# A GNN layer on one core: code tables of the next group turned at pair 3, tensor work taken off GpSimd, chunk rows stored later

## The chip, the cores and the metric

One core of one Trainium2 chip runs the whole layer as a single program. Five engines have queues of their own: PE (TensorE), DVE (VectorE), ACT (ScalarE), POOL (GpSimd) and SP (SyncE, which only issues transfers here). The metric is the device time of one execution in microseconds, the median of three.

## The reference

```
h   = relu(layernorm(x))                      # x: 6250 x 128
agg = segment_sum(h[src] @ W_msg.T, dst)      # 200000 edges, dst sorted
agg = agg / max(deg, 1)
o   = relu(h @ W_self.T + b_self + agg)
out = x + layernorm(o) * gamma + beta
```

The edges are sorted by `dst`, most of them at low nodes; `src` is random.

## The kernel before, in words

The 6250 nodes lie in 49 tiles of 128 (`NT`). The 200000 edges are cut into 1600 chunks of 125. Two neighbouring destination nodes are a window; a chunk is worked once for every window that it touches, and each such visit is a step. 120 steps are a group, and there are 40 groups, the last one short (five pairs). The kernel gathers no node rows. For each step it builds from one-hots the count of edges from each source node into the two nodes of the window, writes these counts as a column pair of `slab`, and multiplies the whole `h` by `slab`.

**Start.** SP loads `dst`, `src` and `x`. ACT and DVE pack each chunk into a row of 313 words: destinations, and for each source its tile number, the high part and the low part of its place in the tile. Tile and low part are quotients rounded to integers: ACT scales (`tile_f`, `low_f`, L553, L554), DVE adds and subtracts a large constant (`round_tiles` L727, `round_lows` L732), and `pack_parts` (L738, L740) takes the remainders. The first 240 rows go to `chunk_head` in HBM (L564), all rows to `chunk_rows` (L565), both from ACT's queue. DVE and PE find the chunk and the window of each step; POOL gathers the rows of groups 0 and 1 from `chunk_head` (L407), and those of later groups from `chunk_rows`. SP then stores `cont_rows`, waits for both gathers, and loads `same_win`, the bias, `gamma` and `beta`, and fills `agg_rows` with zeros.

**Layer norm of x.** It goes by five batches of ten tiles (`BT`, `NB`): statistics and shifts on DVE (`first_stats`, `first_shifts`), the square root on ACT (`first_std`), the scaled relu on ACT tile by tile (`tile_ln`, L494); batch 3 alone is scaled and shifted by two tensor operations on POOL (`normalize`) and clipped by ACT (`relu_x`). The result is split into an f16 high part on ACT (`high_part`, L499) and an f16 low part on POOL (`low_part`, L436). PE needs the low part of a batch (`lo_ready`) from the products of group 0 on.

**A group.** ACT turns gathered destinations into codes (`make_slots`, after the slab copy of pair 1). PE turns the codes and the source parts (`turn`, after pair 6) into `p_misc`, and ACT copies them, doubled, into `tabs` (`turn_codes`, L484, after the slab copy of pair 7). From `tabs` DVE builds the digit one-hots of the whole group (`digits`: `high_oh` L872, `low_oh` L874) and then, in six steps of two pairs each, `oh_pairs` (L886) and `oh_cell` (L889), in a ring of four buffers. A pair is ten steps: PE counts it (`counts`, ten matmuls, L1021) into one half of `p_cnt`, ACT copies it to `slab` (L611), and PE may count into that half again when the copy is done. Between the counts of group g, PE does the 98 products of group g - 1 (`products`, L1031). DVE scans the sums (`join`), PE multiplies by `W_msg` (`rows_of`, L1052), ACT scales by the inverse degree (`scale_rows`), POOL scatters the rows to `agg_rows` (L415). The order of each engine's instructions is written out by hand with `if u == ...` and `if b == ...`; semaphores tie the engines together.

**Side work of the groups.** POOL's `group(g)` waits for the tabs of group g, gathers the rows of group g + 2, and scatters group g - 3. Groups 3 to 15 also compute `h @ W_self.T + b_self` two tiles at a time (`turn_h` at pairs 1 and 8, `self_of` at 3 and 10, with ACT's `copy_ht` and `copy_self`); these share the bank `p_misc` with the code tables. In groups 4 to 8 POOL adds `beta` to a batch of `x` (`add_beta`, L441). DVE splits the bias into three bf16 parts (`split_bias`) in group 1. From about group 17 on, finished output tiles are loaded, normalized and stored, ten batches of four tiles spread over the groups (`add_self`, `out_stats`, `out_shifts`, `scale_out` on DVE; `relu_o`, `out_std`, `out_ln` on ACT), and the last nine tiles after the last group.

Of the kernel before, what the change touches and what calls it, by code (L numbers as in the profile page):

```python
# [20 lines left out]
def build_layer(nc, x, src, dst, w_msg, w_self, b_self, gamma, beta, out):  # L21
# [93 lines left out]
    tile_f = edges(1, F32)  # L115
    low_f = h_hi[0:CP].rearrange("p t d -> p (t d)").bitcast(F32)[:, 0:CI * EC].rearrange("p (i e) -> p i e", i=CI)
    tile_r = h_lo[0:CP].rearrange("p t d -> p (t d)").bitcast(F32)[:, 0:CI * EC].rearrange("p (i e) -> p i e", i=CI)
    low_r = oh_pairs[0:CP].rearrange("p r s c -> p (r s c)").bitcast(F32)[:, 0:CI * EC].rearrange("p (i e) -> p i e", i=CI)
# [102 lines left out]
    tiles_f = sem("tiles_f")  # L221
    tiles_r = sem("tiles_r")
    lows_f = sem("lows_f")
    lows_r = sem("lows_r")
# [20 lines left out]
    scaled_x = sem("scaled_x")  # L245
    shifted_x = sem("shifted_x")
# [83 lines left out]
    with nc.Block() as block:  # L330
# [3 lines left out]
        def _(sp):  # L334
# [6 lines left out]
            for b in range(NB):  # L341
                if b == NB - 1:
                    sp.wait_ge(padded, 1)
                for p, t, part in node_tiles(x, b * BT, KB[b]):
                    sp.dma_start(x_f32[p, b * BT + t.start:b * BT + t.stop, :], part).then_inc(x_landed[b], 16)
            sp.dma_start(w_in[:, 0, :], w_msg).then_inc(w_landed, 16)
            sp.dma_start(w_in[:, 1, :], w_self).then_inc(w_landed, 16)

            sp.wait_ge(cont_turned, 1)
            sp.dma_start(cont_rows, cont_t[:, :]).then_inc(cont_stored, 16)  # L350
            sp.wait_ge(gathered[0], 16)
            sp.wait_ge(gathered[1], 16)
            sp.wait_ge(cont_stored, 16)
            sp.dma_start(same_win[:, :], cont_rows.rearrange("(a g) k -> a (g k)", a=1).to_broadcast([128, NG * G])).then_inc(same_landed, 16)
            sp.dma_start(bias_in[:, :], b_self.rearrange("(a d) -> a d", a=1).to_broadcast([3, D])).then_inc(bias_landed, 16)
# [34 lines left out]
        def _(gp):  # L390
# [35 lines left out]
            def normalize(b):  # L426
                t = slice(b * BT, b * BT + KB[b])
                gp.wait_ge(shift_ready, b + 1)
                gp.tensor_tensor(h_f32[:, t, :], x_f32[:, t, :], rstd[:, t].unsqueeze(2).to_broadcast([NP, KB[b], D]), ALU.mult).then_inc(scaled_x, 1)
                gp.wait_ge(scaled_x, 1)  # L430
                gp.tensor_tensor(h_f32[:, t, :], h_f32[:, t, :], shift[:, t].unsqueeze(2).to_broadcast([NP, KB[b], D]), ALU.add).then_inc(shifted_x, 1)

            def low_part(b):
                t = slice(b * BT, b * BT + KB[b])
                gp.wait_ge(hi_ready, b + 1)
                gp.tensor_tensor(h_lo[:, t, :], h_f32[:, t, :], h_hi[:, t, :], ALU.subtract).then_inc(lo_ready, 1)  # L436

            def add_beta(b):
                t = slice(b * BT, b * BT + KB[b])
                gp.wait_ge(h_ready, b * BT + KB[b])  # L440
                gp.tensor_tensor(x_f32[:, t, :], x_f32[:, t, :], beta_bc[:, :].unsqueeze(1).to_broadcast([NP, KB[b], D]), ALU.add).then_inc(xb_ready, 1)  # L441

# [10 lines left out]
            gp.wait_ge(nodes_ready, 1)  # L453
            gp.wait_ge(zeroed, landed(0, NT))
            gp.wait_ge(vec_landed, 32)
            group(1)
            low_part(3)
            low_part(4)
# [10 lines left out]
        def _(act):  # L469
# [26 lines left out]
            def high_part(b):  # L496
                t = slice(b * BT, b * BT + KB[b])
                act.wait_ge(h_ready, b * BT + KB[b])
                act.activation(h_hi[:, t, :], h_f32[:, t, :], ACT.Copy).then_inc(hi_ready, 1)  # L499

            def relu_x(b):
                t = slice(b * BT, b * BT + KB[b])
                act.wait_ge(shifted_x, 1)
                act.activation(h_f32[:, t, :], h_f32[:, t, :], ACT.Relu).then_inc(h_ready, KB[b])
# [45 lines left out]
            for h in range(2):  # L550
                i = slice(h * CH, (h + 1) * CH)
                act.wait_ge(src_landed[h], 16)
                act.activation(tile_f[:, i, :], src_in[:, i, :], ACT.Copy, scale=1.0 / NP, bias=-(NP - 1) / 2.0 / NP).then_inc(tiles_f, 1)  # L553
                act.activation(low_f[:, i, :], src_in[:, i, :], ACT.Copy, scale=1.0 / LOW, bias=-(LOW - 1) / 2.0 / LOW).then_inc(lows_f, 1)  # L554
            for h in range(2):
                i = slice(h * CH, (h + 1) * CH)
                act.wait_ge(tiles_r, h + 1)
                act.activation(packed_h[:, i, 2, :], tile_r[:, i, :], ACT.Copy, scale=1.0 / SLOT_STEP).then_inc(packed_tiles, 1)
# [17 lines left out]
            tile_ln(1, 0, KB[1])  # L576
            high_part(1)

            def first_group(u):
                if u == 0:  # L580
                    first_std(2)
                if 1 <= u < 6:
                    tile_ln(2, 2 * (u - 1), 2)
                if u == 2:
                    first_std(3)
                if u == 6:
                    high_part(2)
                    first_std(4)
                if u == 10:
                    relu_x(3)  # L590
                    high_part(3)

            def second_group(u):
                if u < -(-KB[4] // 2):
                    tile_ln(4, 2 * u, min(2, KB[4] - 2 * u))
                if u == 5:
                    high_part(4)
                if u == 3:
                    act.wait_ge(w_turned, 1)
                    act.activation(wm_t[:, :], p_out[:, 0:D], ACT.Copy, scale=1.0 / HSCALE).then_inc(w_ready, 1)  # L600
                    act.activation(ws_t[:, :], p_out[:, D:2 * D], ACT.Copy, scale=1.0 / HSCALE).then_inc(w_ready, 1)

            def group(g, pairs=PPG):
                par = g % 2
                for u in range(pairs):
# [7 lines left out]
                    if u == 1 and g + 1 < NG:  # L613
# [5 lines left out]
                    if u == 7 and g + 1 < NG:  # L619
# [4 lines left out]
                    if 0 <= n < len(self_batches) and u in (2, 9):  # L624
                        copy_ht(n)
                    if 0 <= n < len(self_batches) and u in (4, 11):
# [23 lines left out]
        def _(v):  # L650
# [73 lines left out]
            def round_tiles(h):  # L724
                i = slice(h * CH, (h + 1) * CH)
                v.wait_ge(tiles_f, h + 1)
                v.tensor_scalar(tile_r[:, i, :], tile_f[:, i, :], MAGIC, MAGIC, ALU.add, ALU.subtract).then_inc(tiles_r, 1)  # L727

            def round_lows(h):
                i = slice(h * CH, (h + 1) * CH)  # L730
                v.wait_ge(lows_f, h + 1)
                v.tensor_scalar(low_r[:, i, :], low_f[:, i, :], MAGIC, MAGIC, ALU.add, ALU.subtract).then_inc(lows_r, 1)  # L732

            def pack_parts(h):
                i = slice(h * CH, (h + 1) * CH)
                v.wait_ge(tiles_r, h + 1)
                v.wait_ge(lows_r, h + 1)
# [400 lines left out]
```

## Time and profile before

| | us |
|---|---|
| median of three runs | 831.05 |
| lowest, highest | 826.26, 831.25 |
| the profiled execution | 834.91 |
| its span, first to last instruction | 833.1 |

| engine | busy us | share of the span |
|---|---|---|
| PE | 719.7 | 86% |
| DVE | 735.0 | 88% |
| ACT | 599.9 | 72% |
| POOL | 142.5 | 17% |

The mean granted clock of TensorE was 0.982 of full speed. A share is a mean over stages: DVE is nearly full in the late groups and PE in the middle ones, while in the first 40 us both mostly wait. To see which engine sets the time of a stage, one takes the windows of that stage and the wait table, not the shares.

### The profile page before, as it was taken

Reading aid. Unit: us, or ns where it says so; the run is one execution under the profiler, and the core shown is the slowest. Engines: PE = TensorE matmul, PEld = TensorE weight load, DVE = VectorE, ACT = ScalarE, POOL = GpSimd, SP = SyncE. Lnnn points to the kernel's source line nnn. Section 1 sums busy time; section 2 is a strip of 40 time slices with the busy share of each in tenths; the row PEclk is TensorE's granted clock in tenths of the full one; section 3 lists DMA queues with packets and bytes.
Section 4 is the critical chain, followed back from the end, with each engine's and each line's share of the span. In section 5 each row is a group of like instructions: output and inputs, shape, how many; then the busy total and the mean of one; then the engine's idle time right before and its main releaser. Section 6 shows DMA issues by size and latency. Waiting matters only on the chain.

```text
span 833.1 us, 21913 instructions
## 1 busy us (share of the span) xinstructions
PE 719.7 (86%) x9331; PEld 654.8 (79%) x9331; DVE 735.0 (88%) x1211; ACT 599.9 (72%) x850; POOL 142.5 (17%) x106
## 2 busy tenths in 40 slices
PE   1123799889889999999999999999999999999992
PEld 0113688779779999998998888988888988889881
DVE  6498888889887888888989999999999999999947
ACT  4265777667667777777777878888787878788841
POOL 0134211213121111111111111111111121111010
PEclk9999999999999999999999999999999999999996
DMA  8660000000000000000000100001010101010002
GB/s 226 165 199 8 1 10 17 3 11 12 12 12 12 13 20 12 16 14 13 13 25 20 43 26 27 26 26 46 18 39 13 37 16 46 21 36 26 26 6 72
DMA packets 30939, 28.82 MB, mean 35 GB/s; under 512 B 2428, under 2 KB 28013, under 8 KB 30601
## 3 DMA queue, kind: packets, MB, share of 16 engines
q1 hardware_dynamic: 26864, 15.91, 6.9%
q0 software_dynamic: 3840, 9.22, 3.8%
q10 hardware_dynamic: 140, 2.30, 1.0%
q8 instruction: 74, 1.21, 0.6%
q14 instruction: 21, 0.17, 0.1%
HBM read 15.50 MB, written 13.56 MB: 35 GB/s over the span
## 4 chain that ended last, share of the span: by engine, by line
PE 48%; DVE 37%; issue 7%; ACT 5%; DMA 3%; SPq 0%; POOLq 0%; DVEq 0%; ACTq 0%
PE p_main L1031 26%; PE p_cnt L1021 17%; DVE oh_cell L889 12%; DVE low_oh L874 8%; DVE oh_pairs L886 6%; DVE high_oh L872 4%; ACT tabs L484 3%; PE p_misc L1071 2%; DMA edge_rows<-chunk_head,chunk_of 1%; DVE slot_oh L900 1%; DMA h_f<-in_dst 1%; PE p_degs L1040 1%; DVE sums L838 1%; ACT slab L611 1%; ACT h_f L494 1%
## 5 line engine op out<-in xcount | busy, mean ns | idle before, releaser
L611 ACT ACTIVATE slab<-p_cnt 128x980 f16<-128x980 f32 x473 | 464.1, 990 | 176.4 <-PE p_cnt L1021 172.5
L1031 PE MATMUL p_main<-slab,h_hi 128*128 128x240 f16 (+1 forms) x1960 | 427.2, 266 | 0.8 <-ACT rows L543 0.8
L1031 PE MATMUL p_main<-slab,h_lo 128*128 128x240 f16 (+1 forms) x1960 | 426.5, 266 | 0.0
L1021 PE MATMUL p_cnt<-oh_cell,oh_pairs 125*128 125x98 f16 x4730 | 292.7, 210 | 61.8 <-DVE oh_cell L889 57.0
L1021 PEld LDWEIGHTS p_cnt<-oh_cell,oh_pairs 125*128 125x128 fp8e4 x4730 | 253.3, 99 | 87.2 <-DVE oh_cell L889 73.9
L889 DVE TENSOR_TENSOR oh_cell<-iota_cell,tabs 125x1960 f16<-125x1960 f16 (+1 forms) x237 | 289.9, 1223 | 0.0
L1031 PEld LDWEIGHTS p_main<-slab,h_hi 128*128 128x128 f16 x1960 | 191.9, 98 | 10.1 <-issue 1.0
L886 DVE TENSOR_TENSOR oh_pairs<-high_oh,low_oh 125x1280 uint16<-125x1280 uint16 (+1 forms) x237 | 199.1, 840 | 0.0
L1031 PEld LDWEIGHTS p_main<-slab,h_lo 128*128 128x128 f16 x1960 | 191.8, 98 | 8.8
L407 POOL DMA_INDIRECT edge_rows<-chunk_rows,chunk_of x38 | 57.6, 1515 | 459.7 <-ACT tabs L484 459.5
L874 DVE TENSOR_TENSOR low_oh<-iota_low,tabs 125x1920 fp8e4<-125x1920 f16 x40 | 86.0, 2151 | 0.0
L415 POOL DMA_INDIRECT agg_rows<-rows,row_of x40 | 46.3, 1157 | 157.8 <-ACT rows L543 154.4
L900 DVE TENSOR_SCALAR slot_oh<-tabs 125x120 f16<-125x120 f16 x80 | 14.1, 218 | 50.8 <-ACT tabs L484 50.8
L872 DVE TENSOR_TENSOR high_oh<-iota_high,tabs 125x1920 uint16<-125x1920 f16 x40 | 46.0, 1151 | 0.0
L484 ACT ACTIVATE tabs<-p_misc 125x960 f16<-125x960 f32 x40 | 38.5, 963 | 0.0
L838 DVE TENSOR_TENSOR_SCAN sums<-same_win,sums,p_main 128x120 f32<-128x120 f16 (+1 forms) x78 | 30.9, 432 | 0.0
L1052 PE MATMUL p_main<-wm_t,sums 128*120 128x128 f32 (+1 forms) x160 | 25.2, 281 | 6.2 <-DVE sums L838 6.2
L543 ACT ACTIVATE rows<-p_main,deg_inv 120x128 f32<-120x128 f32 (+1 forms) x80 | 24.7, 365 | 5.1 <-PE p_main L1052 5.1
L1052 PEld LDWEIGHTS p_main<-wm_t,sums 128*120 128x120 f32 (+1 forms) x160 | 21.0, 189 | 6.7 <-DVE sums L838 6.5
L826 DVE TENSOR_TENSOR_SCAN deg_scan<-same_win,deg_scan,p_degs 2x120 f32<-2x120 f16 x39 | 17.5, 449 | 9.6 <-PE p_degs L1040 9.3
L475 ACT ACTIVATE slots_left<-edge_rows,slot_top 120x125 f32<-120x125 f32 x40 | 15.9, 398 | 7.1 <-DMA edge_rows<-chunk_head,chunk_of 7.1
L436 POOL TENSOR_TENSOR h_lo<-h_f,h_hi 128x1280 f16<-128x1280 f32 (+1 forms) x5 | 13.9, 2780 | 39.4 <-ACT h_hi L499 39.4
(154 smaller groups left out, 400.7 us busy)
## 6 DMA issues: line engine op xcount, KB each, us to landing
agg_rows<-zero_row SPq DMA_DIRECT2D x1, 3072.0 KB
x_f<-in_x SPq DMA_DIRECT2D x4, 640.0 KB, 10.9
o_in<-agg_rows SPq DMA_DIRECT2D x10, 256.0 KB, 2.8
out<-o_in SPq DMA_DIRECT2D x10, 256.0 KB, 2.5
chunk_rows<-slab ACTq DMA_DIRECT2D x1, 1956.2 KB
same_win<-cont_rows SPq DMA_DIRECT2D x1, 1200.0 KB, 6.3
h_f<-in_dst SPq DMA_DIRECT2D x1, 781.2 KB
slab<-in_src SPq DMA_DIRECT2D x2, 390.6 KB
```

What stands on the lines that cost most here:

```text
L407: gp.indirect_dma_start(out=edge_rows[:, g % 2, :], out_offset=None, in_=chunk_rows if rows is None else rows, in_offset=bass.IndirectOffs ...
L415: gp.indirect_dma_start(out=agg_rows, out_offset=bass.IndirectOffsetOnAxis(ap=row_of[0:steps, g:g + 1], axis=0), in_=rows[0:steps, g % 2, ...
L484: act.activation(tabs[:, g % 2, :, :, :], p_tabs.unsqueeze(3).to_broadcast([EC, 4, G, 2]), ACT.Copy).then_inc(tabs_ready, 1)
L611: act.activation(slab[:, par, :, u * PS * WIN:(u + 1) * PS * WIN].rearrange("p t (b c) -> p b t c", b=2), p_cnt[:, u % 2, :, 0:US * MC].re ...
L838: last = v.tensor_tensor_scan(sums[:, par, c], same_win[:, g * G:g * G + steps], p_main[:, par, c], 0.0 if g == 0 else sums[:, 1 - par, NC ...
L872: v.tensor_tensor(high_oh[:, :, :, :], iota_high[:, :, :].unsqueeze(1).to_broadcast([EC, G, HIGH, 2]), tabs[:, par, 0, :, :].unsqueeze(2). ...
L874: v.tensor_tensor(low_oh[:, :, :].rearrange("p s (c e) -> p s c e", e=2), iota_low[:, :].rearrange("p (c e) -> p c e", e=2).unsqueeze(1).t ...
L886: v.tensor_tensor(oh_pairs[:, r, 0:steps, :].rearrange("p s (a b) -> p s a b", a=HIGH), high_oh[:, k, :, :].rearrange("p s a e -> p (s a) ...
L889: v.tensor_tensor(oh_cell[:, r, 0:steps, :].rearrange("p s (c e) -> p s c e", e=2), iota_cell[:, :].rearrange("p (c e) -> p c e", e=2).uns ...
L1021: mm = pe.matmul(o, oh_part[:, r, k, :], oh_cell[:, r, k, :].rearrange("p (t r) -> p t r", r=WIN), start=(s == 0), stop=(s == US - 1), ski ...
L1031: mm = pe.matmul(p_main[:, par, 0:cols], (h_hi, h_lo)[part][:, a, :], slab[:, par, a, 0:cols], start=(m == 0), stop=(m == 2 * NT - 1))
L1052: mm = pe.matmul(p_rows[0:steps, g % 2, q, :], sums[:, g % 2, q:steps * WIN:WIN], wm_t[:, :], start=True, stop=True)
```

## The change

Five edits go together.

- **Tabs.** `make_slots` of the next group comes after the slab copy of pair 0 (was 1), `turn` after pair 2 (was 6), the copy into `tabs` after the slab copy of pair 3 (was 7). The first self batch of a group moves from pairs 1 to 4 to pairs 4 to 7, since it shares the bank with the tables.
- **POOL.** It keeps only gathers and scatters. `low_part` goes to DVE, into the steps of groups 0 and 1. Batch 3 is normalized on ACT like the others, by `tile_ln`. `add_beta` goes to DVE, ten pieces of up to five tiles, one in each of groups 4 to 13.
- **Chunk rows.** Their store moves from ACT's queue, right behind the head, to SP's queue behind the wait for the first two gathers. `cont_rows`, the weights and `same_win` now follow it; the bias load moves ahead of it.
- **Rounding.** ACT writes tile and low part as int32, and the four rounding steps of DVE are gone.
- **Order.** `split_bias` runs on DVE ahead of group 0; `tile_ln`, `high_part` and `first_std` are spread anew over the pairs of groups 0 and 1; the weights are copied at pair 10 of group 0 rather than pair 3 of group 1.

The core of the diff:

```diff
+            sp.dma_start(bias_in[:, :], ...).then_inc(bias_landed, 16)
+            sp.wait_ge(gathered[0], 16)
+            sp.wait_ge(gathered[1], 16)
...
+            sp.dma_start(rows_packed, packed[:, :, :]).then_inc(chunks_stored, 16)
+            sp.wait_ge(cont_turned, 1)
+            sp.dma_start(cont_rows, cont_t[:, :]).then_inc(cont_stored, 16)
             sp.dma_start(w_in[:, 0, :], w_msg).then_inc(w_landed, 16)
             sp.dma_start(w_in[:, 1, :], w_self).then_inc(w_landed, 16)
...
             gp.wait_ge(chunks_stored, 16)
-            group(0)
-            low_part(0)
-            low_part(1)
-            low_part(2)
-            normalize(3)
...
-            for g in range(2, NG):
+            for g in range(NG):
+                if g == 3:
+                    gp.wait_ge(nodes_ready, 1)
+                    gp.wait_ge(zeroed, landed(0, NT))
                 group(g)
-                if 4 <= g < 4 + NB:
-                    add_beta(g - 4)
...
-                act.activation(tile_f[:, i, :], src_in[:, i, :], ACT.Copy, ...).then_inc(tiles_f, 1)
+                act.activation(tile_i[:, i, :], src_in[:, i, :], ACT.Copy, ...).then_inc(tiles_i, 1)
...
             def first_group(u):        # ACT, group 0
+                if u < 5:
+                    tile_ln(1, 2 * u, 2)
+                if u == 3:
+                    first_std(2)
+                if u == 5:
+                    high_part(1)
+                if 5 <= u < 10:
+                    tile_ln(2, 2 * (u - 5), 2)
+                if u == 10:
+                    high_part(2)
+                    act.wait_ge(w_turned, 1)
+                if u == 6:
+                    first_std(3)
+                if u == 8:
+                    first_std(4)
+                if u == 11:
+                    tile_ln(3, 0, 4)
             def second_group(u):       # ACT, group 1
+                if u == 0:
+                    tile_ln(3, 4, 3)
+                if u == 1:
+                    tile_ln(3, 7, 3)
+                    high_part(3)
+                if 2 <= u < 5:
+                    tile_ln(4, 3 * (u - 2), 3)
                 if u == 5:
                     high_part(4)
...
-                    if u == 1 and g + 1 < NG:
+                    if u == 0 and g + 1 < NG:
                         make_slots(g + 1)
-                    if u == 7 and g + 1 < NG:
+                    if u == 3 and g + 1 < NG:
                         turn_codes(g + 1)
...
             first_stats(1)             # DVE, ahead of group 0
+            split_bias()
...
             def first_group(b):        # DVE, group 0
+                if b == 0:
+                    first_shifts(1)
+                    first_stats(2)
+                if b == 1:
+                    low_part(0)
+                if b == 2:
+                    first_shifts(2)
+                    first_stats(3)
+                if b == 3:
+                    low_part(1)
+                    first_stats(4)
+                if b == 4:
+                    first_shifts(3)
+                if b == 5:
+                    first_shifts(4)
+                    low_part(2)
...
+                    if g == 1 and b in (0, 2):
+                        low_part(3 + b // 2)
+                    if 4 <= g < 14 and b == 4:
+                        add_beta(g - 4)
...
-                    if u == 6 and g + 1 < NG:
+                    if u == 2 and g + 1 < NG:
                         turn(g + 1)
-                    if 0 <= n < len(self_batches) and u in (1, 8):
+                    if 0 <= n < len(self_batches) and u in (4, 8):
                         turn_h(n)
```

## Rows read from the trace of the kernel before

**Rows 1.** The page, part 4: shares of the span in the chain of waits.
```profile
PE 48%; DVE 37%; issue 7%; ACT 5%; DMA 3%; SPq 0%; POOLq 0%; DVEq 0%; ACTq 0%
```

**Rows 2.** Windows: stretch, its us, busy us (count) of each engine, clock, DMA.
```profile
22.00:38.00 16.00, 2.26 (x9) 1.73 (x9) 8.15 (x55) 1.57 (x5) 2.33 (x2) 1.00 0.60 164
...
70.83:103.48 32.65, 18.28 (x196) 15.78 (x197) 29.49 (x34) 20.00 (x30) 14.20 (x6) 0.95 0.02 5
...
103.48:121.06 17.58, 16.59 (x231) 15.27 (x228) 15.65 (x21) 13.11 (x16) 2.28 (x2) 1.00 0.04 10
...
121.06:139.62 18.56, 18.03 (x242) 16.56 (x239) 15.86 (x21) 13.95 (x21) 2.66 (x2) 1.00 0.04 11
...
139.62:250.50 110.88, 101.31 (x1224) 90.03 (x1222) 94.08 (x105) 73.86 (x107) 27.20 (x15) 0.94 0.04 11
...
269.42:288.34 18.92, 18.92 (x248) 17.37 (x246) 15.93 (x21) 14.60 (x23) 2.54 (x2) 1.00 0.05 14
...
436.00:790.00 354.00, 342.50 (x4601) 313.48 (x4599) 346.67 (x557) 286.70 (x397) 53.88 (x39) 1.00 0.10 29
```

**Rows 3.** Timeline of DVE, group 4: start us, us, engine, line, operation.
```profile
144.88 1.17 DVE L889 TENSOR_TENSOR oh_cell<-iota_cell,tabs 125x1960 f16<-125x1960 f16 x1
145.97 0.88 DVE L886 TENSOR_TENSOR oh_pairs<-high_oh,low_oh 125x1280 uint16<-125x1280 uint16 x1
146.77 4.23 DVE L889 TENSOR_TENSOR oh_cell<-iota_cell,tabs 125x1960 f16<-125x1960 f16 x1
```

**Rows 4.** Timeline of POOL, the same stretch.
```profile
147.04 2.92 POOL L441 TENSOR_TENSOR x_f<-x_f,beta_bc 128x1280 f32<-128x1280 f32 x1
```

**Rows 5.** Waits, 436 to 790: who for whom, us in total, times, longest.
```profile
DVE slot_oh L900 <- ACT tabs L484: 6.3, 12, 1.2
...
PE p_cnt L1021 <- DVE oh_cell L889: 11.5, 20, 1.1
```

**Rows 6.** Waits of PE, 380 to 435.
```profile
PE p_cnt L1021 <- DVE oh_cell L889: 1.6, 3, 0.5
```

**Rows 7.** Timeline of all engines, the start.
```profile
14.57 0.67 DVE L727 TENSOR_SCALAR h_lo<-slab 100x1000 f32<-100x1000 f32 x1
...
21.64 0.60 ACTq L564 DMA_DIRECT2D chunk_head<-slab  x1
...
25.75 2.02 DVE L660 BATCH_NORM_STATS2 stats<-x_f 128x6 f32<-128x128 f32 x10
...
27.52 1.24 POOL L407 DMA_INDIRECT edge_rows<-chunk_head,chunk_of  x1 [24.89 <-issue]
...
40.78 0.35 DVE L900 TENSOR_SCALAR slot_oh<-tabs 125x120 f16<-125x120 f16 x2 [8.33 <-ACT tabs L484]
...
44.30 3.11 DVE L886 TENSOR_TENSOR oh_pairs<-high_oh,low_oh 125x1280 uint16<-125x1280 uint16 x1
...
48.56 1.81 PE L1021 MATMUL p_cnt<-oh_cell,oh_pairs 125*128 125x98 f16 x20 [8.91 <-DVE oh_cell L889]
```

**Rows 8.** Groups by line and shape: busy us, mean ns of one, idle before.
```profile
L494 ACT ACTIVATE h_f<-x_f,shift,rstd 128x128 f32<-128x128 f32 x39 | 16.4, 481 | 5.8 <-DVE shift L674 5.8
...
L499 ACT ACTIVATE h_hi<-h_f 128x1280 f16<-128x1280 f32 x4 | 5.1, 1268 | 0.1
...
L611 ACT ACTIVATE slab<-p_cnt 128x980 f16<-128x980 f32 x473 | 464.1, 990 | 176.4 <-PE p_cnt L1021 172.5
...
L477 ACT ACTIVATE codes<-slots_left,slot_max 120x125 f16<-120x125 f32 x40 | 16.1, 402 | 1.3
...
L807 DVE TENSOR_TENSOR o_in<-o_in,h_f 128x512 f32<-128x512 f32 x10 | 6.6, 658 | 0.4 <-DMA o_in<-agg_rows 0.4
...
L857 DVE TENSOR_TENSOR bias_r<-bias_in,bias 3x128 f32<-3x128 f32 x1 | 0.3, 280 | 0.0
```

**Rows 9.** The tile edge_rows: how long its transfers took to land.
```profile
DMA to landing us min/median/max: 3.3/3.5/10.3
```

**Rows 10.** The page, part 6: KB, and us from issue to landing.
```profile
same_win<-cont_rows SPq DMA_DIRECT2D x1, 1200.0 KB, 6.3
```

More of the change, by code:

```diff
@@ L114, in build_layer @@
     src_in = edges(0, I32)
[L115 to L118, printed above, removed]
+    tile_i = edges(1, I32)
+    low_i = h_hi[0:CP].rearrange("p t d -> p (t d)").bitcast(I32)[:, 0:CI * EC].rearrange("p (i e) -> p i e", i=CI)
     packed = overlay(1, 0, CI * ROW * 4)[0:CP].bitcast(F32).rearrange("p (i w) -> p i w", i=CI)
@@ L220, in build_layer @@
     src_landed = [sem("src_landed0"), sem("src_landed1")]
[L221 to L224, printed above, removed]
+    tiles_i = sem("tiles_i")
+    lows_i = sem("lows_i")
     packed_low = sem("packed_low")
@@ L424, in group @@
                     scatter(g - 3)
[L426 to L441, printed above, removed]
             gp.wait_ge(chunks_ready, 1)
@@ L781, in _, with split_bias @@
             v.tensor_tensor(row_of[:, :], window[:, :], p_misc[0:G, 0:NG], ALU.add).then_inc(nodes_ready, 1)
+            def split_bias():
+                v.wait_ge(bias_landed, 16)
+                own(v.tensor_copy(bias_1[:, :], bias_in[:, :]))
+                own(v.tensor_tensor(bias_r[:, 0, :], bias_in[:, :], bias_1[:, :], ALU.subtract))
+                own(v.tensor_copy(bias_2[:, :], bias_r[:, 0, :]))
+                v.tensor_tensor(bias_r[:, 1, :], bias_r[:, 0, :], bias_2[:, :], ALU.subtract)
+                own(v.tensor_scalar(bias_m[:, :], bias_m[:, :], 0.0, None, ALU.is_equal))
+                own(v.tensor_scalar(bias_s[:, 0, :], bias_in[:, :], bias_m[:, 0:1], None, ALU.mult))
+                own(v.scalar_tensor_tensor(out=bias_s[:, 1, :], in0=bias_r[:, 0, :], scalar=bias_m[:, 1:2], in1=bias_s[:, 0, :], op0=ALU.mult, op1=ALU.add))
+                for r in range(2):
+                    last = v.scalar_tensor_tensor(out=bias_3[:, r, :], in0=bias_r[:, 1, :], scalar=bias_m[:, 2:3], in1=bias_s[:, 1, :], op0=ALU.mult, op1=ALU.add)
+                last.then_inc(bias_ready, 1)
             first_stats(0)
@@ L785, in _, with low_part, add_beta @@
             first_stats(1)
-            def first_group(b):
-                first_shifts(b + 1)
-                if b + 2 < NB:
-                    first_stats(b + 2)
+            split_bias()
+            def low_part(b):
+                t = slice(b * BT, b * BT + KB[b])
+                v.wait_ge(hi_ready, b + 1)
+                v.tensor_tensor(h_lo[:, t, :], h_f32[:, t, :], h_hi[:, t, :], ALU.subtract).then_inc(lo_ready, 1)
+            def add_beta(q):
+                t = slice(5 * q, min(5 * q + 5, NT))
+                if q == 0:
+                    v.wait_ge(vec_landed, 32)
+                    v.wait_ge(h_ready, NT)
+                v.tensor_tensor(x_f32[:, t, :], x_f32[:, t, :], beta_bc[:, :].unsqueeze(1).to_broadcast([NP, t.stop - t.start, D]), ALU.add).then_inc(xb_ready, 1)
+            def first_group(b):
+                if b == 0:
+                    first_shifts(1)
[13 more added lines that the diff above has]
+                    low_part(2)
             def out_stats(j):
```

110 lines of the change are left out of this document (29 added, 81 removed).

## The prediction

> **What bounds the kernel now.** I read the chain of waits first. It is nearly all PE (48%) and DVE (37%), with ACT at 5% and DMA at 3% [rows 1]; so POOL's work can matter only through what it does to those two. Next I cut the span at the starts of the copies into `tabs`, one stretch per group [rows 2]. In 269.42 to 288.34 PE is busy for the whole 18.92 us: there the bound is PE's instruction stream, and DVE with 15.93 has room. Five stretches of the same make, 139.62 to 250.50, take 110.88 us at a granted clock of 0.94, against 5 x 18.92 = 94.6. Their cause is in the timelines: `oh_cell` takes 4.23 us, where an undisturbed one takes 1.17; a plain step of one-hots, from start to start, is 1.09 + 0.80, about 1.85 taken here [rows 3], and POOL's `x_f<-x_f,beta_bc` lies inside it for 2.92 us [rows 4]. From 436 to 790 the wait table has PE waiting 20 times for `oh_cell`, 11.5 us, and DVE 12 times for the `tabs` copy, 6.3 us [rows 5]; from 380 to 435 PE waits 1.6 [rows 6]. That is a ring: pair 6 turns the codes, ACT copies them at pair 7, DVE needs 3.5 us for its digits (40.78 to 44.30) [rows 7] and a one-hot step, and only then can PE open the next group.
>
> **The sum** stands against the profiled execution, 834.9 us (3.9 above the median of the runs, 831.05).
>
> **add_beta off POOL.** Five tensor adds leave POOL, ten of half the size join DVE in groups 4 to 13. Nearest DVE row: 128x512 f32 in 0.66 [rows 8], so 640 columns are 0.8, scaled. 15.9 + 0.8 = 16.7 stays under PE's 18.92, which hides it; without that cover it would cost 10 x 0.8 = 8. Gain 110.9 - 94.6 = **16.3**. Bounds: nothing if the adds collide as badly on DVE, no more than 16.3, since PE fills what is left. I take 16.3, as PE-filled groups of this very form are in the trace.
>
> **Tabs at pair 3.** No instruction is added; turn, copy and `make_slots` move. The ring then has about nine pairs to close in instead of five. What binds next: in 382 to 436 PE, which gets its 1.6 back; in 436 to 790 DVE, busy 346.67 of 354.00 [rows 2]. DVE can lose at most its 6.3 of waiting for tabs, and some of that reappears where PE is the fuller engine: I take **5**, between 0 and 6.3. Groups 2 and 3: PE busy 16.59 of 17.58 and 18.03 of 18.56, so **1.5**. The last group opens without the wait: **0.3**. On ACT the bunching is `make_slots` (2 x 0.40) ahead of the second slab copy and the tabs copy (about the 0.99 of a slab) ahead of the fifth [rows 8]. Behind them stand slab copies that free `p_cnt` two pairs later. Laying them at 0.9 apart against PE's pairs of about 1.4, slab 1 is ready 0.7 before count 3 needs it, and where `turn_h` now waits for the tabs of the next group (pair 4), the tabs come 0.3 before it. So nothing is lost, with little room: that is the rival below. `gather(g+2)` still has over a group for its 3.5 us [rows 9].
>
> **Start, gains.** The four DVE roundings go: the first starts at 14.57, and they keep packing back by 2.4, so the head store leaves at 19.2 in place of 21.64. The ScalarE conversions only change their output type; I cost that at nothing (bounds: none to a second pass, 4 x 1 us). The gather issued at 27.52 took 10.3 to land, others 3.3 to 3.5 [rows 7, 9]; in 22 to 38 the queues moved 164 GB/s [rows 2], chiefly the chunk rows, which now go out behind it. With issue at about 25.1 it lands at 28.6 (30.5 if the x loads hold the head up). From landing (37.82) to `slot_oh` (40.78) were 3.0 us; so tabs at about 31.6. But DVE now splits the bias first: 9 small steps at 0.28 are 2.5 [rows 8], after two `first_stats` of about 3.0 each (ten of its parts are 2.02 [rows 7]); free at 32.5. DVE's digits begin 8.3 earlier than 40.78, and `oh_pairs` at 44.30 no longer takes 3.11 in place of 0.8. First one-hots end at 37.8, about 10.7 earlier than the 48.5 at which PE begins to count [rows 7].
>
> SP's queue: chunk rows at 30.2, some 9 to 12 us for 1.96 MB at 164 to 220 GB/s (the first is the row's; the second leaves the gathers' pauses out) [rows 2], then `cont_rows`, the weights, `same_win` (6.3 to land [rows 10]): there at about 50. `scan_deg(0)` stands in DVE's queue at about 51, with all later one-hots behind it; a miss costs what it is late, up to 4. POOL's `gather(2)`, held by the chunk rows to about 42, is needed at 75. The weights are needed at about 60; the zero fill after them only by group 3.
>
> **Start, losses.** Low parts move from POOL (off everybody's way but for collisions) to DVE: five of 1280 columns at 1.4, scaled from 0.66 for 512: 6.9. Worse, they wait in DVE's queue for ACT's `high_part`, which sits behind slab copies, which need DVE's own earlier one-hots. Group 0 from 37.8: five steps 9.2, statistics 8.7, shifts 1.3, scan 0.4, three low parts 4.2, and waits for ACT 1.7 + 1.0 + 3.5, `low_part(2)` being the last: 67.8. Group 1: digits 3.5, a step 1.85, then `low_part(3)` waits for one count (0.9 of the 1.81 for two [rows 7]), two slabs 1.8, `make_slots` 0.75, six tiles at 0.39 (2.4) and `high_part` 1.27 [rows 8]: 7.2 us; 80.3. Low part and two steps: 85.4. `low_part(4)` needs pairs 2 to 5 on PE and ACT, nine tiles, the tabs copy and 1.2 more: 8.4 if PE runs as in the late groups [rows 2], 11.0 if at half that pace; I take 9.7, 95.1. Then 1.3, scan 0.45, three steps 5.6: DVE opens group 2 at **102.4**. Before, that is the tabs copy at 103.48 [rows 2] plus 1.0, 104.5. So of 10.7 gained, **2.1** is left; I allow -6 to +9, for no row shows a low part on DVE nor these waits.
>
> One choice there can be checked on a page. The stretch 70.83 to 103.48, PE busy 18.28 of 32.65, had a mean granted clock of 0.95, so of 1.2 and 2.4 GHz mostly the upper level was granted [rows 2]. The Trainium skill, "TensorE: Matmul & The Clock Gate" (What's actually happening), says the throttled state is the default and activity releases it; by it the two long waits put all of group 1 at the lower level, and the start would gain 0.8 instead of 2.1; the trace agrees only in part.
>
> Sum: 16.3 + 1.6 + 5 + 1.5 + 0.3 + 2.1 = 26.8. 834.9 - 26.8 = 808.1; from the median 804.3. I forecast **805**.
>
> **Rivals.**
> *A, the start loses:* ACT's share of groups 0 and 1 is longer than laid out, or `same_win` is late. For it: DVE, ACT and PE wait for each other in a circle there. It takes 6 instead of giving 2: 813, at worst 820. Chance 0.17.
> *B, the start keeps its lead:* if PE and ACT run the low-part waits down by half, some 9 us come back: 796. Against: each is a sum of instructions in one queue. 0.08.
> *C, tabs gain nothing:* DVE in 436 to 790 has 346.67 of 354.00; small gaps may fill the rest, and ScalarE's bunching takes the 1.5: 812. 0.10.
> *D, slower:* the slab copies come late. Between slab 0 and 1 stands `make_slots`, and tabs before slab 4; room 0.3 to 0.7 a group. From 0.75 lost in each of 36 groups the whole gain is gone; if both pieces (1.6) were paid in full, 36 x 1.6 = 58, 862; half of it 833 to 840. For it: `p_cnt` has two halves only. Against: the full PE stretches of 18.92 had the same pieces on ACT. 0.05.
> *E, the collisions are not POOL's tensor work:* DVE would be as slow without. For it: POOL also gathers inside these stretches. Against: the two spans fit to 0.3 us [rows 3, 4], and the slow stretches are where the adds are. Then 821. 0.03.
> Forecast 0.57.
>
> **Numbers.** The range holds the forecast with its unknown costs (798 to 812), C and most of A, and leaves out A's end, D, E and part of B: 796 to 817. A measurement here tells 1% from no change, 822.7 and 839.4 being the marks. Faster: forecast, B, C and A less its tail, 0.90; within: E's part, A's tail, D's weak form, 0.06; slower 0.04.
>
> **What would show it.** No `oh_cell` near 4.2; 18.92 in groups 4 to 8; DVE's wait for tabs near nothing after 436, PE waiting under 7 there; first `slot_oh` near 32.5; two long DVE waits for `h_hi` in front of low parts 3 and 4; `slot_oh` of group 2 at 102. PE waiting for ACT's slab in each group would make it wrong (D), a late `scan_deg(0)` is A.

## The result, and the profile after

| | before | after |
|---|---|---|
| median, us | 830.96 (826.26 to 831.25) | **809.29** (808.71 to 809.78) |
| ratio, 95% interval | | 0.9752 (0.9716 to 0.9787) |
| the profiled execution, us | 834.91 | 809.62 |
| its span, us | 833.1 | 807.8 |
| mean granted clock | 0.982 | 0.965 |

The change makes the kernel 2.5% faster. The forecast was 805, the range 796 to 817. The profiled execution of before lay 4 above its median, so its span gives 25.3 us where the medians give 21.7; the ledger below is made of the two spans. The two mean clocks can't be set side by side: up to 89.4 the windows of before show 1.00, though PE's matmuls run there at the pace of the lower level (see "The granted clock" below).

The chain of waits of the changed kernel, shares of the span by engine, against [rows 1]:

```profile
PE 50%; DVE 32%; ACT 11%; issue 5%; DMA 1%; SPq 0%; POOLq 0%; DVEq 0%
```

DVE's share fell by 5 points and ACT's rose by 6: where the time now hangs on ACT is told with experiments 4 and 5. A ledger says where the 25 us came from. It takes the start of the first slab copy of a group (the row of ACT's `slab<-p_cnt` that opens it) in both kernels:

| up to the opening of group | before | after | lead | gained in this part | forecast |
|---|---|---|---|---|---|
| 0 | 54.03 | 39.16 | 14.9 | 14.9 | |
| 1 | 87.09 | 74.00 | 13.1 | -1.8 | |
| 2 | 110.64 | 109.71 | 0.9 | -12.2; start in all 0.9 | 2.1 |
| 4 | 147.14 | 145.41 | 1.7 | 0.8 | 1.5 |
| 9 | 258.02 | 239.58 | 18.4 | 16.7 | 16.3 |
| 16 | 389.70 | 369.96 | 19.7 | 1.3 | 0 |
| 20 | 460.18 | 437.46 | 22.7 | 3.0 | 1.6 |
| 39 | 796.57 | 771.04 | 25.5 | 2.8 | 5 |

Windows of the changed kernel (stretch, its us, then busy us and count of PE, PE's weight loads, DVE, ACT and POOL, then granted clock, DMA share and GB/s), cut at `tabs` copies as in [rows 2]; they begin at the copies for groups 1, 2, 4, 10, 21 and 22:

```profile
47.84:90.28 42.44, 16.79 (x156) 13.64 (x154) 25.76 (x68) 27.42 (x51) 1.08 (x1) 0.56 0.31 95
90.28:114.38 24.10, 17.68 (x219) 15.78 (x217) 18.00 (x23) 15.17 (x20) 1.08 (x1) 0.86 0.03 8
...
131.26:225.42 94.16, 94.16 (x1224) 86.14 (x1222) 81.34 (x110) 73.47 (x107) 30.26 (x10) 1.00 0.05 13
244.25:263.09 18.84, 18.84 (x249) 17.24 (x246) 16.42 (x23) 14.70 (x23) 6.13 (x2) 1.00 0.05 14
...
442.13:460.11 17.98, 17.10 (x235) 15.64 (x232) 17.62 (x33) 14.94 (x23) 4.26 (x2) 1.00 0.11 30
460.11:477.38 17.27, 17.09 (x235) 15.64 (x232) 17.22 (x25) 13.97 (x21) 2.67 (x2) 1.00 0.10 30
```

Five groups of the middle now take 94.16 us instead of 110.88, with PE busy for all of it: 18.83 a group, a little under the 18.92 of the best groups before. Of the 16.7 us, 9.6 are four waits of PE that are gone. The other 7.2 are PE itself: its 1224 matmuls took 101.31 us before [rows 2] and 94.16 now, mostly because after each of the four waits it ran at the lower of its two clock levels for a while (granted clock 0.94 over the stretch, 1.00 now). The counts of one pair, 0.61 us at the upper level, took before, right behind the first of these waits:

```profile
151.06 1.00 PE L1021 MATMUL p_cnt<-oh_cell,oh_pairs 125*128 125x98 f16 x10 [2.47 <-DVE oh_cell L889]
```

The last two lines of the windows are a pair of late groups: in the first, which also finishes an output batch, neither PE nor DVE is full, and that is where the forecast of 5 was missed. The first two are the start, where PE is busy for 34 of 67 us.

DVE's timeline in the start (start us, us, engine, line, operation, in brackets idle time before it and what ended it), against [rows 7]:

```profile
14.80 1.19 DVE L703 SCALAR_TENSOR_TENSOR slab<-slab,h_hi 100x1000 f16<-100x1000 int32 x1
...
32.65 0.33 DVE L888 TENSOR_SCALAR slot_oh<-tabs 125x120 f16<-125x120 f16 x2
...
51.25 0.39 DVE L828 TENSOR_TENSOR_SCAN deg_scan<-same_win,p_degs 2x120 f32<-2x120 f16 x1
...
66.00 1.49 DVE L766 TENSOR_TENSOR h_lo<-h_f,h_hi 128x1280 f16<-128x1280 f32 x1 [3.25 <-ACT h_hi L474]
...
80.21 1.49 DVE L766 TENSOR_TENSOR h_lo<-h_f,h_hi 128x1280 f16<-128x1280 f32 x1 [7.31 <-ACT h_hi L474]
...
95.22 1.36 DVE L766 TENSOR_TENSOR h_lo<-h_f,h_hi 128x1152 f16<-128x1152 f32 x1 [9.87 <-ACT h_hi L474]
...
102.39 0.33 DVE L888 TENSOR_SCALAR slot_oh<-tabs 125x120 f16<-125x120 f16 x2
```

The packing follows at once on an int32 tile. The first one-hots begin at 32.65, 8.1 earlier than in [rows 7]. Then DVE stands 20.4 us in three waits for ACT's high parts. PE starves behind it, in the same stretch:

```profile
72.96 1.81 PE L1011 MATMUL p_cnt<-oh_cell,oh_pairs 125*128 125x98 f16 x20 [8.74 <-DVE oh_cell L877]
...
83.59 1.00 PE L1011 MATMUL p_cnt<-oh_cell,oh_pairs 125*128 125x98 f16 x10 [7.21 <-DVE oh_cell L877]
...
98.80 1.00 PE L1011 MATMUL p_cnt<-oh_cell,oh_pairs 125*128 125x98 f16 x10 [6.42 <-DVE oh_cell L877]
```

So a lead of 14.9 us at the first copy is 0.9 by group 2.

### The profile page after: what moved, and what is told of

Same layout as the page of the kernel before. It is cut to its first block, busy times and chain, and to the rows that moved or that the text cites. A ratio compares the mean times of both kernels' runs of the same rounds, so it can differ in the third digit from the quotient of the medians.

```text
span 807.8 us, 21924 instructions
## 1 busy us (share of the span) xinstructions
PE 712.4 (88%) x9331; PEld 651.1 (81%) x9331; DVE 716.0 (89%) x1222; ACT 603.2 (75%) x859; POOL 180.4 (22%) x94
## 4 chain that ended last, share of the span: by engine, by line
PE 50%; DVE 32%; ACT 11%; issue 5%; DMA 1%; SPq 0%; POOLq 0%; DVEq 0%
PE p_main L1021 27%; PE p_cnt L1011 16%; DVE oh_cell L877 10%; ACT slab L586 6%; DVE oh_pairs L874 5%; DVE low_oh L862 5%; DVE high_oh L860 3%; DVE stats L635 2%; PE p_misc L1061 2%; ACT o_in L503 2%; PE p_main L1042 1%; ACT tabs L457 1%; DVE mv L638 1%; DVE sums L840 1%; DMA h_f<-in_dst 1%
## 5 line engine op out<-in xcount | busy, mean ns | idle before, releaser
L1011 PEld LDWEIGHTS p_cnt<-oh_cell,oh_pairs 125*128 125x128 fp8e4 x4730 | 256.9, 99 | 68.9 <-DVE oh_cell L877 61.4
L877 DVE TENSOR_TENSOR oh_cell<-iota_cell,tabs 125x1960 f16<-125x1960 f16 (+1 forms) x237 | 276.0, 1164 | 0.0
L874 DVE TENSOR_TENSOR oh_pairs<-high_oh,low_oh 125x1280 uint16<-125x1280 uint16 (+1 forms) x237 | 191.3, 807 | 0.0
L407 POOL DMA_INDIRECT edge_rows<-chunk_rows,chunk_of x38 | 117.9, 3103 | 289.0 <-ACT tabs L457 242.9
L415 POOL DMA_INDIRECT agg_rows<-rows,row_of x40 | 58.1, 1453 | 306.8 <-ACT rows L513 306.8
L766 DVE TENSOR_TENSOR h_lo<-h_f,h_hi 128x1280 f16<-128x1280 f32 (+1 forms) x5 | 7.3, 1460 | 20.4 <-ACT h_hi L474 20.4
L467 ACT ACTIVATE h_f<-x_f,shift,rstd 128x128 f32<-128x128 f32 x49 | 20.7, 484 | 0.5 <-DVE shift L649 0.5
L503 ACT ACTIVATE o_in<-o_in,shift,rstd 128x128 f32<-128x128 f32 x40 | 19.7, 493 | 0.0
```

Source lines behind the costliest of these rows:

```text
L407: gp.indirect_dma_start(out=edge_rows[:, g % 2, :], out_offset=None, in_=chunk_rows if rows is None else rows, in_offset=bass.IndirectOffs ...
L415: gp.indirect_dma_start(out=agg_rows, out_offset=bass.IndirectOffsetOnAxis(ap=row_of[0:steps, g:g + 1], axis=0), in_=rows[0:steps, g % 2, ...
L874: v.tensor_tensor(oh_pairs[:, r, 0:steps, :].rearrange("p s (a b) -> p s a b", a=HIGH), high_oh[:, k, :, :].rearrange("p s a e -> p (s a) ...
L877: v.tensor_tensor(oh_cell[:, r, 0:steps, :].rearrange("p s (c e) -> p s c e", e=2), iota_cell[:, :].rearrange("p (c e) -> p c e", e=2).uns ...
L1011: mm = pe.matmul(o, oh_part[:, r, k, :], oh_cell[:, r, k, :].rearrange("p (t r) -> p t r", r=WIN), start=(s == 0), stop=(s == US - 1), ski ...
```

## The experiments

Unless another kernel is named, each is an edit of the changed kernel; ratios are to the kernel before, run beside it.

**1. The adds of beta back on POOL.**

```diff
                 group(g)
+                if 4 <= g < 4 + NB:
+                    add_beta(g - 4)        # POOL, 128x1280, groups 4 to 8
...
-                    if 4 <= g < 14 and b == 4:
-                        add_beta(g - 4)    # DVE, 128x640, groups 4 to 13
```

> The changed kernel with one edit: the adds of beta go back to GpSimd, five batches in groups 4 to 8. Theory (GpSimd's tensor work stops VectorE's two-input one-hots while it runs): one oh_cell or oh_pairs near 4.2 us in each of groups 4 to 8, and 3 us for each, less what the earlier tabs now leave as slack (about 2 us of lead): 5 to 16 us more, 815 to 825. Rival (the slow stretches come from elsewhere, the gathers above all): no long one-hots, 809 to 811.

Measured: 809.59 us, ratio 0.9763 (0.9704 to 0.9822). Nothing of the gain is lost, against my theory. DVE's timeline, and then POOL's, in group 4 of this kernel:

```profile
148.20 0.45 DVE L837 TENSOR_TENSOR_SCAN deg_scan<-same_win,deg_scan,p_degs 2x120 f32<-2x120 f16 x1 [3.15 <-PE p_degs L1037]
148.58 1.00 DVE L883 TENSOR_TENSOR oh_pairs<-high_oh,low_oh 125x1280 uint16<-125x1280 uint16 x1
```

```profile
145.97 2.92 POOL L431 TENSOR_TENSOR x_f<-x_f,beta_bc 128x1280 f32<-128x1280 f32 x1
```

The add, 145.97 to 148.89, lies for 2.2 of its 2.9 us in a wait of DVE's of 3.15; in group 10 of the kernel before, the same wait is 0.44. With the tabs early DVE is ahead at this place and waits, in all five groups, so the collision mostly doesn't happen. Whether it would cost anything is the question of experiment 8.

**2. The tabs alone.** The kernel before with the tabs edits (`make_slots`, `turn`, the copy, the first self batch, the weights' copy) and nothing else; POOL keeps its tensor work.

```diff
-                    if u == 7 and g + 1 < NG:
+                    if u == 3 and g + 1 < NG:
                         turn_codes(g + 1)
...
-                    if u == 6 and g + 1 < NG:
+                    if u == 2 and g + 1 < NG:
                         turn(g + 1)
```

> The kernel before with one part of the change alone: slots at pair 0, turn after pair 2, tabs at pair 3, self batch at pairs 4 to 7 (and the weights copied at pair 10 of group 0, which the earlier turn needs). Theory (the ring of turn, tabs, digits and one-hots is what PE waits for after group 16): some 8 us less by the sums read off the changed kernel (0.8 in groups 2 and 3, 1.3 in 9 to 15, 3.0 in 16 to 19, 2.8 later), so about 823, and up to 5 more if the lead also covers part of the collisions in groups 4 to 8. Rival (the gain after group 9 comes with the quiet GpSimd, not with the tabs): 829 to 831.

Measured: 810.88 us (810.23 to 811.90), ratio 0.9782 (0.9722 to 0.9842). One edit of the five gives nearly all: 19.2 of the 20.8 us between the changed kernel and the median of before that was run beside it, 830.05. Groups 4 to 8 take 18.83 each with POOL's adds in them; the adds fall into the same wait of DVE as in experiment 1.

**3. All but the tabs.** The changed kernel with `make_slots`, `turn` and the copy at their old pairs.

```diff
-                    if u == 3 and g + 1 < NG:
+                    if u == 7 and g + 1 < NG:
                         turn_codes(g + 1)
...
-                    if u == 2 and g + 1 < NG:
+                    if u == 6 and g + 1 < NG:
                         turn(g + 1)
```

> The changed kernel with the tabs put back: slots at pair 1, turn after pair 6, tabs at pair 7, self batch at pairs 1 to 4. Theory: groups of 17.58 and more again after group 16, 18.92 in groups 4 to 15, no collisions: 8 us more, 817. Rival (GpSimd's tensor work alone made the difference): 809 to 811.

Measured: 816.76 us (815.89 to 817.77), ratio 0.9853 (0.9793 to 0.9913): 7.5 over the changed kernel, and still 13.3 under before. Groups 4 to 14 take 18.92. So a quiet POOL too, without the tabs, cures groups 4 to 8. The two parts alone are worth 13.3 and 19.2, together 20.8: 11.7 us are the same microseconds, give or take some 5, as the runs of before spread from 822.57 to 832.69 here.

**8. The adds made to collide.** Experiment 1, with the add held back until DVE has finished the fourth one-hot step of the group, so that it must lie beside the next one.

```diff
+                gp.wait_ge(onehots_ready, BPG * (b + 4) + 4)
                 gp.tensor_tensor(x_f32[:, t, :], x_f32[:, t, :], beta_bc..., ALU.add)
```

> The adds of beta on GpSimd once more (809.6 as they fell), now held until VectorE has finished the fourth one-hot step of the group, so that they must meet its two-input work instead of its wait for the degree counts. Theory (GpSimd stops VectorE for some 3 us as before, but with the tabs early VectorE has a lead and 3 us of slack in groups 4 to 8, so PE does not see it): a VectorE instruction of 3 to 4.3 us in each of the five groups, the groups still 18.83 or at most 0.5 longer: 809 to 812. Rival (each hit costs PE 3 to 4 as in the kernel before, and the adds were harmless only by falling into the wait): 821 to 829.

Measured: 808.97 us (808.72 to 809.32), ratio 0.9729 (0.9681 to 0.9776). DVE's timeline of group 4, and POOL's:

```profile
148.53 0.45 DVE L838 TENSOR_TENSOR_SCAN deg_scan<-same_win,deg_scan,p_degs 2x120 f32<-2x120 f16 x1 [3.15 <-PE p_degs L1038]
...
151.44 3.11 DVE L884 TENSOR_TENSOR oh_pairs<-high_oh,low_oh 125x1280 uint16<-125x1280 uint16 x1
```

```profile
150.96 2.90 POOL L432 TENSOR_TENSOR x_f<-x_f,beta_bc 128x1280 f32<-128x1280 f32 x1 [4.67 <-DVE oh_cell L887]
```

`oh_pairs` takes 3.11 instead of 0.8, and so in each of the five groups (2.81 to 3.11). The windows of the same kernel (columns as above) show what that costs:

```profile
150.30:169.10 18.80, 18.80 (x247) 17.20 (x245) 17.96 (x22) 14.66 (x22) 5.58 (x3) 1.00 0.04 13
```

Nothing: PE is busy throughout. From 140 to 240 DVE waits for `p_degs` 12.8 us in the changed kernel and 6.6 here. The hit is paid out of that wait.

These are not the hits of [rows 3], though. There the add met the second one-hot step of the group, here the fifth. In group 10 of the kernel before, which no add meets, the second `oh_cell` and PE's count of it are

```profile
276.57 1.17 DVE L889 TENSOR_TENSOR oh_cell<-iota_cell,tabs 125x1960 f16<-125x1960 f16 x1
278.23 0.62 PE L1021 MATMUL p_cnt<-oh_cell,oh_pairs 125*128 125x98 f16 x10
```

a lead of 0.49 us. In the changed kernel it is 2.47 (257.08 to 259.55). At the fifth step the lead is 3.38 before and 3.46 now: a hit there would have been free in the old ring too. The kernel before shows as much. Its adds met the second step in groups 4, 5, 7 and 8, which take 23.02, 23.08, 22.89 and 22.81; in group 6 the add met the third, where group 10 has a lead of 2.57, and the group takes 19.08:

```profile
193.89 3.54 DVE L886 TENSOR_TENSOR oh_pairs<-high_oh,low_oh 125x1280 uint16<-125x1280 uint16 x1
```

So a hit costs what the lead at its step doesn't cover, and that is shown. That the early tabs make a hit on the second step harmless is not shown, since no run places one there; by a lead of 2.47 and a hold of 3.06 (4.23 less 1.17) up to 0.6 us a group might stay, an estimate.

**4. The low parts later.** The low parts of batches 2, 3 and 4 go behind steps 1, 3 and 5 of group 1, instead of step 5 of group 0 and steps 0 and 2 of group 1.

```diff
                     first_shifts(4)
-                    low_part(2)
...
-                    if g == 1 and b in (0, 2):
-                        low_part(3 + b // 2)
+                    if g == 1 and b in (1, 3, 5):
+                        low_part(2 + b // 2)
```

> The changed kernel with the low parts of batches 2, 3 and 4 later in VectorE's queue: behind steps 1, 3 and 5 of group 1 in place of step 5 of group 0 and steps 0 and 2 of group 1. Theory (VectorE's 20.4 us of waits for the high parts held its own one-hots, and so PE and ScalarE, in a circle): the three waits fall to under 4 us together, what then binds group 1 is ScalarE with some 21 us of work, and group 2 opens 9 to 13 us earlier: 797 to 801. Rival (ScalarE or PE at the lower clock set the pace there anyway): under 3 us, 806 to 809.

Measured: 791.53 us (791.17 to 791.76), ratio 0.9543 (0.9485 to 0.9601). It gives 17.8 us, more than either theory had. The wait table of DVE in the first 125 us (who for whom, us in total, times, longest), first of the changed kernel, then of this one:

```profile
DVE h_lo L766 <- ACT h_hi L474: 20.4, 3, 9.9
```

```profile
DVE h_lo L766 <- ACT h_hi L474: 2.7, 1, 2.7
```

Of 20.4 us of waiting 2.7 stay, and group 2 opens at 91.81 instead of 109.71, 17.9 earlier. The same work is done by the same engines; only its place in DVE's queue differs. Not all of the gain is waiting, and this is the part that the theory left out: from the opening of group 0 to that of group 2, PE's 361 matmuls take 34.79 us in the changed kernel and 32.21 here, where the upper clock level was granted from 73.8 on. These 2.6 us come with the shorter waits; the other 15.3 are the waits themselves. The two stretches, first of the changed kernel, then of this one:

```profile
39.16:109.71 70.55, 34.79 (x361) 29.52 (x359) 47.41 (x110) 45.86 (x78) 3.56 (x3) 0.69 0.26 77
39.14:91.81 52.67, 32.21 (x361) 27.27 (x359) 46.15 (x109) 45.33 (x79) 3.69 (x3) 1.00 0.34 103
```

**9. The low parts on POOL.** Experiment 5 (below), with all five low parts back on POOL, one after `group(0)` and four after `group(1)`.

```diff
-                    low_part(1)            # DVE (all five go)
...
                 group(g)                   # POOL
+                if g == 0:
+                    low_part(0)
+                if g == 1:
+                    for b in range(1, NB):
+                        low_part(b)
```

> The changed kernel with scale_out later (805.3 by itself) and all five low parts back on GpSimd, which waits for the high parts in its own queue. Theory (what the low parts cost on VectorE is the waiting in its queue, not their 7 us of work): group 2 opens as early as with the low parts later on VectorE, give or take collisions of some 2 to 3 us each on the one-hots: 786 to 794, beside 788.3 for that kernel. Rival (the start is bound by ScalarE's and PE's share, and moving low parts off VectorE's queue gives nothing beyond what reordering gave by chance): above 798.

Measured: 788.47 us (788.29 to 788.67), ratio 0.9468 (0.9412 to 0.9524): 16.8 under experiment 5. It collides, as POOL's timeline and then DVE's show:

```profile
76.54 6.59 POOL L429 TENSOR_TENSOR h_lo<-h_f,h_hi 128x1280 f16<-128x1280 f32 x1 [9.13 <-ACT h_hi L484]
85.39 2.44 POOL L429 TENSOR_TENSOR h_lo<-h_f,h_hi 128x1152 f16<-128x1152 f32 x1 [2.25 <-ACT h_hi L484]
```

```profile
85.52 4.32 DVE L863 TENSOR_TENSOR low_oh<-iota_low,tabs 125x1920 fp8e4<-125x1920 f16 x1
```

But POOL does the waiting (9.13), where it stops nobody. With experiment 4 this says what the low parts cost in the changed kernel: not their 7.3 us of DVE, but the work queued behind their waits.

**5. The output's scaling later.** `scale_out` waits for ACT's `out_ln`; it goes from the fifth to the sixth step of its group.

```diff
                                 out_shifts(j)
+                    if b == batches - 1:
+                        for j in range(STREAMED):
                             if g == OB_GROUP[j] + 5:
                                 scale_out(j)
```

> The changed kernel with scale_out behind the last one-hot step of its group in place of the fifth. Theory (with the tabs at pair 3 ScalarE finishes out_ln later, and VectorE, nearly full, waits for it in every second group from 20 on): the wait of o_in for ScalarE, 3.0 us in nine groups, goes, a pair of groups falls from 35.24 toward the 34.8 that VectorE is busy: 2 to 4 us less, 805.5 to 807.5. Rival (VectorE or ScalarE is simply full there): 809 to 810.

Measured: 805.30 us (805.14 to 805.56), ratio 0.9686 (0.9639 to 0.9733), 4.0 under the changed kernel. The wait table of DVE in the late groups (408 to 760), first of the changed kernel:

```profile
DVE o_in L816 <- ACT o_in L503: 3.0, 9, 0.9
DVE deg_scan L828 <- PE p_degs L1030: 0.3, 2, 0.2
```

and then of this one:

```profile
DVE deg_scan L828 <- PE p_degs L1032: 0.3, 2, 0.2
```

The wait for `o_in` is gone, and PE's wait for `oh_cell` falls from 9.2 to 5.5 us (408 to 760). It was a new wait, absent from the same table of before: the tabs copy of pair 3 comes in ACT's queue ahead of three of the four `out_ln` pieces (pairs 2 to 5), and DVE had no room to stand for them.

**6. Chunk rows stored early**, from ACT's queue right behind the head, as before.

```diff
             act.dma_start(head_packed, ...)
+            act.dma_start(rows_packed, packed[:, :, :]).then_inc(chunks_stored, 16)
```

> The changed kernel with the store of all chunk rows back on ScalarE's queue right behind the head. Theory: the first gather lands near 10 us after its issue again in place of 3.2, VectorE's first slot_oh moves from 32.65 to 36 or later, and the whole start is serial behind it: 3 to 5 us more, 812 to 815. Rival (VectorE, busy with statistics and the bias until 32.7, and the waits for the high parts later hide it): 809 to 810.

Measured: 815.91 us (815.23 to 816.66), ratio 0.9816 (0.9768 to 0.9864): 6.6 worse. The tile view of `edge_rows` and DVE's timeline of this kernel:

```profile
DMA to landing us min/median/max: 3.0/5.8/10.7
```

```profile
38.20 0.35 DVE L883 TENSOR_SCALAR slot_oh<-tabs 125x120 f16<-125x120 f16 x2 [6.33 <-ACT tabs L451]
```

The slow landing of [rows 9] is back (10.7), the first one-hots begin 5.6 later, and 5.5 of the delay are still there when group 39 opens (776.52 against 771.04). The medians, 6.6 apart, say a little more than the traces.

**10. Rounding on DVE again**, in place, four instructions ahead of the packing.

```diff
+                v.tensor_scalar(tile_i[:, i, :], tile_i[:, i, :], MAGIC, MAGIC, ALU.add, ALU.subtract)
...
+                v.tensor_scalar(low_i[:, i, :], low_i[:, i, :], MAGIC, MAGIC, ALU.add, ALU.subtract)
             pack_parts(0)
```

> The changed kernel with the rounding back on VectorE: ScalarE writes f32, VectorE rounds tile and low part in place, four instructions of 0.67. Theory (VectorE's packing is serial to the head store and to the statistics): first slot_oh 2.4 later, at 35, and the whole 2.4 to the end: 811 to 812.5. Rival (the x loads or the gather hold the head in any case): 809 to 810.

Measured: 811.29 us (810.77 to 812.18), ratio 0.9746 (0.9688 to 0.9804): 2.0 worse by the medians. The first `slot_oh` starts at 34.60 instead of 32.65, 1.95 later; from group 2 on the two traces lie 1.2 to 1.3 apart, so that 1 to 2 us is as much as can be said.

**7. Experiments 4 and 5 together.**

> The low parts later (measured 791.5) and scale_out later together. Theory: the places are 100 us apart and on different waits, so the gains add: 788 to 790. Rival: scale_out gives nothing: 791 to 792.

Measured: **788.34 us** (787.17 to 788.62), ratio 0.9483 (0.9437 to 0.9529). This is the best version, 2.6% under the changed kernel. The two gains, 17.8 and 4.0, make 21.8; together they give 21.0. They lie in different stages and add.

## Why the prediction was right, and where not

The total came out 4 from the forecast; its terms did not fare alike. Most of the 4 is not in the terms: the sum of 26.8 was read off the profiled execution of before and then taken from the median, 3.9 lower. Against the profiled executions it says 808.1, and 809.62 was measured. The misses of the terms, from -2.2 to +1.4 in the ledger, cancel to 1.3, and that is luck.

**add_beta off POOL, 16.3: the step holds, but not it alone.** Groups 4 to 8 gained 16.7. Experiment 3, in which the adds are off POOL and the tabs late, takes 94.6 for them where the kernel before took 110.88: the 16.3 of the step, from its cause; the gathers are still in it, so rival E is out. What the step missed is that the tabs do the same. Experiment 2 has the gain with POOL as it was, and experiments 1 and 8 lose nothing with the adds back on POOL. The loss needed both an add beside a two-input step of DVE and too little lead at that step; taking either away cures it. I costed the tabs in these groups at nothing, so the loss was counted once and the sum held. By the medians, everything but the tabs is worth 13.3 us and the tabs alone 19.2; the adds alone were not run.

**Tabs in the late groups, 5: mis-sized, 2.8.** The step let PE and DVE run into each other's room and found nothing late on ACT. Rival D named the bunching on ACT but looked for it at PE's slab copies. It came at DVE: `scale_out` waits up to 0.9 us a time for `out_ln`. With that wait gone (experiment 5) 4.0 more come. As a sign I had named PE waiting under 7 us after 436; it was 9.2 from 408 to 760, a miss that shows the same.

**Groups 2 to 3, 9 to 19: 0.8, 1.3 and 3.0 for 1.5, 0 and 1.6.** The 1.5 was counted twice in part: 0.98 of it is PE's wait just ahead of the opening of group 2 (at 109.98), which the start's term holds already. The 1.6 were PE's waits of some three groups, and the part of the ledger has four. Where PE is full a group now takes 18.83 or 18.84 instead of 18.92, and 16.88 in groups 16 to 19. PE's own stream became shorter, which I had not counted. It comes with the tabs (18.83 in experiment 2, 18.92 in experiment 3). That `turn` now runs next to other short matmuls is my guess; no run tests it.

**The start, 2.1: 0.9 measured.** Each step was close: head store 19.51 (19.2 forecast), gather issued 25.21 (25.1), first `slot_oh` 32.65 (32.5), DVE's waits 3.25, 7.31 and 9.87 (3.5, 7.2 and 9.7), `scan_deg(0)` at 51.25 (51), DVE in group 2 at 102.39 (102.4). What failed is the last step, from DVE's opening of the group to the kernel's: I followed DVE alone. PE came out of its last wait at 98.80 with half of group 1 to do and was not idle again until it opened group 2, so DVE's lead of 2.1 arrives as 0.9. One working in it was wrong without harm: 1.4 us for a low part of 1280 columns does not follow from 0.66 for 512, which scale to 1.65; 1.49 was measured.

**The granted clock** explains the missing 1.2. The first `oh_cell` of group 2 ends at 107.80, against 109.92 before, the 2.1 of the forecast. PE counts it only at 109.06 (in the kernel before at 109.98, at once). After its third wait PE was granted 0.50, the lower of its two levels, up to 102.75: its pairs start 2.92 and 1.84 apart (98.80, 101.71, 103.55), and 1.38 apart afterwards at 1.00. That is 2.0 us, more than the 1.26 by which PE is late; so at the upper level, estimated from these rows, the start would have given its 2.1. The rule of the Trainium skill, "TensorE: Matmul & The Clock Gate" (What's actually happening), that the throttled state is the default and activity releases it, gave 0.8 for the start. The trace agrees: 0.9 was measured, and PE ran at the lower level after each of the three waits, though not in all of group 1 (89.1 to 92.2 at 1.00).

The prediction read the 0.95 of 70.83 to 103.48 as mostly the upper level. That reading was wrong. Up to 89.4 the windows of before show 1.00, but the matmuls show the lower level; so they do in experiment 10, whose windows show 1.00 from 62 to 86. The counts of a pair in the kernel before, in experiment 10, and in the changed kernel at a granted 1.00:

```profile
76.68 1.00 PE L1021 MATMUL p_cnt<-oh_cell,oh_pairs 125*128 125x98 f16 x10 [7.23 <-DVE oh_cell L889]
85.53 1.00 PE L1019 MATMUL p_cnt<-oh_cell,oh_pairs 125*128 125x98 f16 x10 [7.21 <-DVE oh_cell L885]
106.31 0.61 PE L1011 MATMUL p_cnt<-oh_cell,oh_pairs 125*128 125x98 f16 x10
```

Where PE's work is sparse, the time of its matmuls tells the level, and a mean of the clock over the stretch may not.

**What the start held.** It was forecast as a small gain, and it was a large one given back: with the low parts out of the way (experiment 4) group 2 opens 18.8 earlier than before. The prediction had named the waits and their sizes, and rival B even the 9 us to be had by halving them; what it did not ask is whether the waits had to be there at all. The chunk rows (6.6) and the rounding (1 to 2) were worth their edits.

## What to carry to other kernels

Two cures of one wait don't add: value each part of a change once alone and once on top of the others, or the credit goes to the wrong one. A collision or a wait costs only what the slack behind it doesn't cover (4 us at a step with 0.49 of lead, 0.2 at one with 2.57), so look first for an early producer that gives slack. A wait of PE can cost more than itself, as here in groups 4 to 8: 9.6 us of waits and 7.2 at the lower clock level behind them. In an in-order queue, put an instruction that waits as late as its reader allows, or on an engine that has nothing else to do: what it holds up behind it costs more than its own time, here 17.8 us for three low parts of 4.3 us together, 2.6 of them by way of the clock.

## What the hardware showed that was not expected

The hold between DVE and POOL goes both ways. A low part of 128x1280 on POOL took 6.59 us beside DVE's work, where the undisturbed ones took 2.62 (experiment 9). The gathers, which POOL only issues, changed too. The page's row of the changed kernel (count, busy us, mean ns, idle before):

```profile
L407 POOL DMA_INDIRECT edge_rows<-chunk_rows,chunk_of x38 | 117.9, 3103 | 289.0 <-ACT tabs L457 242.9
```

The same 38 took 57.6 us before, 1.5 each. They are now issued beside DVE's one-hot steps instead of its digits, and a longer one is this, from POOL's timeline:

```profile
170.81 4.67 POOL L407 DMA_INDIRECT edge_rows<-chunk_rows,chunk_of  x1 [6.25 <-ACT tabs L457]
```

Here it costs nothing, as the rows are needed a group later. Which of DVE's operations stretch it stays open: in experiment 8 those of the five groups took 1.47 to 1.49 us beside an `oh_cell`.
